# The third block's two attentions as a stage of their own: sums of the probabilities by a product with ones, and heads divided in place of probabilities

### What is the reference?

```python
def _L3_attn_ref(x, Wq, bq, Wk, bk, Wv, bv, Wo, bo):
    def proj(W, b):
        y = x @ W + b
        return y.reshape(B, S, H, Hd).transpose(0, 2, 1, 3)
    Q, K, V = (proj(Wq, bq), proj(Wk, bk), proj(Wv, bv))
    scale = 1.0 / np.sqrt(Hd).astype(np.float32)
    scores = jnp.einsum('bhqd,bhkd->bhqk', Q, K) * scale
    attn = jax.nn.softmax(scores, axis=-1)
    out = jnp.einsum('bhqk,bhkd->bhqd', attn, V)
    out = out.transpose(0, 2, 1, 3).reshape(B, S, D)
    return out @ Wo + bo
```

### What was edited?

The two attentions of the last block call a stage written out for them. Probabilities are left undivided. A product with ones (128 x 32) makes each head's sums of exponentials, repeated on the 32 partitions of the head, in the other half of the bank of the heads; DVE takes the reciprocal of that half (128 x 256) and multiplies the heads by it. The exponentials no longer accumulate sums. One reduction takes both halves' maxima of a head. The four heads' products with the values are issued next to each other, key half by key half, after both pairs' scores and for the item before; each head writes 32 partitions of PSUM. Projections stand between the two pairs of scores, and the output product is that of two items back. Turned probabilities get eight buffers in place of two, values four in place of two. All items are written out in place of hardware loops.

```diff
@@ -282,6 +282,234 @@
+def attention_of_fours(core, name, w_dram, src_t, res, scale, layer, transfers):
+
+    nc, NB, G, hs = core.nc, BATCH, 2, 32
+    N = G * NB
+    first_pair, last_pair = ((0, 0), (1, 2)), ((2, 1), (3, 3))
...
+        v = [sb(f"v{i}", [P, 2, P]) for i in range(4)]
+        probs = [[sb(f"probs{i}_{j}", [P, 2, SEQ]) for j in range(4)] for i in range(2)]
+        probs_t = [[sb(f"probs_t{i}_{j}", [P, 2 * SEQ]) for j in range(4)] for i in range(2)]
+        heads_t, inverse, ones = sb("heads_t", [P, SEQ]), sb("inverse", [P, SEQ]), sb("ones", [P, hs])
+        neg_max = sb("neg_max", [P, 4, 2])
+        qk_p, v_p, out_p, heads_p = core.banks[0], core.banks[1], core.banks[2], core.banks[3]
+        scores_p, turned_p = core.banks[4:6], core.banks[6:8]
...
+                def scores(b, pair):
+                    pe.wait_ge(qk_ready, b + 1)
+                    for n, j in pair:
+                        reached(pe, exp_done, 4 * b + n - 1)
+                        rows = slice(64 * (j // 2), 64 * (j // 2 + 1))
+                        for t in range(2):
+                            last = nc.tensor.matmul(scores_p[n % 2][:, t * SEQ:(t + 1) * SEQ],
+                                                    qk[b % 2][rows, tile_of(2 * (j % 2) + t)], qk[b % 2][rows, 2 * SEQ:],
+                                                    start=True, stop=True)
+                        last.then_inc(scores_ready, 1)
+
+                def turn(k, pair):
+                    for n, j in pair:
+                        pe.wait_ge(exp_done, 4 * k + n + 1)
+                        reached(pe, probs_t_ready, 4 * k + n - 1)
+                        for at in range(4):
+                            last = nc.tensor.transpose(turned_p[n % 2][:, tile_of(at)],
+                                                       probs[k % 2][j][:, at % 2, tile_of(at // 2)], core.ident[:])
+                        last.then_inc(probs_turned, 1)
+
+                def weigh(k):
+                    pe.wait_ge(v_ready, k + 1)
+                    pe.wait_ge(probs_t_ready, 4 * k + 4)
+                    reached(pe, heads_ready, k)
+                    for kt in range(2):
+                        for j in range(4):
+                            of_head = slice(hs * j, hs * (j + 1))
+                            nc.tensor.matmul(heads_p[of_head, 0:SEQ], v[k % 4][:, kt, of_head],
+                                             probs_t[k % 2][j][:, kt * SEQ:(kt + 1) * SEQ], start=kt == 0, stop=kt == 1)
+                    for kt in range(2):
+                        for j in range(4):
+                            of_head = slice(hs * j, hs * (j + 1))
+                            ins = nc.tensor.matmul(heads_p[of_head, SEQ:], ones[:],
+                                                   probs_t[k % 2][j][:, kt * SEQ:(kt + 1) * SEQ], start=kt == 0, stop=kt == 1)
+                            if kt == 1:
+                                ins.then_inc(heads_done, 1)
+
+                def output(k):
+                    pe.wait_ge(heads_ready, k + 1)
+                    reached(pe, added, k)
+                    for t in range(2):
+                        last = nc.tensor.matmul(out_p[:, tile_of(t)], heads_t[:, tile_of(t)], w[k // NB][:, 3 * P:4 * P],
+                                                start=True, stop=True)
+                    last.then_inc(out_ready, 1)
+
+                for a in range(2):
+                    project_qk(a)
+                    project_v(a)
+                scores(0, first_pair)
+                scores(0, last_pair)
+                project_qk(2)
+                scores(1, first_pair)
+                scores(1, last_pair)
+                pe.wait_ge(ones_ready, 1)
+                for k in range(N + 2):
+                    if k < N:
+                        turn(k, first_pair)
+                    if k > 1:
+                        output(k - 2)
+                    if k + 2 < N:
+                        scores(k + 2, first_pair)
+                    if k + 3 < N:
+                        project_qk(k + 3)
+                    if k + 2 < N:
+                        project_v(k + 2)
+                    if k < N:
+                        turn(k, last_pair)
+                    if k + 2 < N:
+                        scores(k + 2, last_pair)
+                    if 0 < k <= N:
+                        weigh(k - 1)
+
+            @block.scalar
+            def _(act):
+                def copy_probs(k, pair):
+                    for n, j in pair:
+                        act.wait_ge(probs_turned, 4 * k + n + 1)
+                        nc.scalar.activation(probs_t[k % 2][j][:], turned_p[n % 2][:], ACT.Copy).then_inc(probs_t_ready, 1)
+
+                def exps(b, pair):
+                    for n, j in pair:
+                        act.wait_ge(max_ready, 4 * b + n + 1)
+                        for t in range(2):
+                            last = nc.scalar.activation(probs[b % 2][j][:, t, :], scores_p[n % 2][:, t * SEQ:(t + 1) * SEQ],
+                                                        ACT.Exp, bias=neg_max[:, j, t:t + 1])
+                        last.then_inc(exp_done, 1)
+
+                for b in range(2):
+                    exps(b, first_pair)
+                    exps(b, last_pair)
+                for k in range(N):
+                    for pair in (first_pair, last_pair):
+                        copy_probs(k, pair)
+                        if k + 2 < N:
+                            exps(k + 2, pair)
+
+            @block.vector
+            def _(dve):
...
+                def maxima(b, pair):
+                    for n, j in pair:
+                        dve.wait_ge(scores_ready, 4 * b + n + 1)
+                        nc.vector.tensor_reduce(neg_max[:, j, :], scores_p[n % 2][:].rearrange("p (t k) -> p t k", t=2), AX,
+                                                ALU.max, negate=True).then_inc(max_ready, 1)
+
+                def divide_heads(k):
+                    dve.wait_ge(heads_done, 4 * k + 4)
+                    nc.vector.reciprocal(inverse[:], heads_p[:, SEQ:]).then_inc(inverse_ready, 1)
+                    dve.wait_ge(inverse_ready, k + 1)
+                    nc.vector.tensor_tensor(heads_t[:], heads_p[:, 0:SEQ], inverse[:], ALU.mult).then_inc(heads_ready, 1)
+
...
+                nc.vector.memset(ones[:], 1.0).then_inc(ones_ready, 1)
+                for a in range(2):
+                    biased_qk(a)
+                    biased_v(a)
+                for b in range(2):
+                    maxima(b, first_pair)
+                    maxima(b, last_pair)
+                    if b == 0:
+                        biased_qk(2)
+                for k in range(N + 2):
+                    if k > 1:
+                        add_output(k - 2)
+                    if k + 2 < N:
+                        maxima(k + 2, first_pair)
+                    if k + 3 < N:
+                        biased_qk(k + 3)
+                    if k + 2 < N:
+                        biased_v(k + 2)
+                        maxima(k + 2, last_pair)
+                    if 0 < k <= N:
+                        divide_heads(k - 1)
@@ -2340,11 +2568,11 @@
             add_row(core, res, bo3[:])
             y3 = block3.enter_context(nc.sbuf_tensor("y3", [P, 2 * TILES, D], F32))
 
-            attention(core, "a3", t["a3"], xn_t, res, groups=2, heads=4, scale=8 ** -0.5, biased=True,
-                      transfers=(lambda sem: send_rows(nc, rows3, places, sorted_rows, sem), 2 * TILES))
+            attention_of_fours(core, "a3", t["a3"], xn_t, res, 8 ** -0.5, 0,
+                               transfers=(lambda sem: send_rows(nc, rows3, places, sorted_rows, sem), 2 * TILES))
             feed_forward_of_chunks(core, "f3", t["f3"], sorted_rows, y_dram, 4, ACT.Gelu)
-            attention(core, "c3", t["a3"], xn_t, res, groups=2, heads=4, scale=8 ** -0.5, biased=True, layer=1,
-                      transfers=(lambda sem: fetch_rows(nc, y_dram, places, y3, sem), 2 * TILES))
+            attention_of_fours(core, "c3", t["a3"], xn_t, res, 8 ** -0.5, 1,
+                               transfers=(lambda sem: fetch_rows(nc, y_dram, places, y3, sem), 2 * TILES))
             add_shares(core, "g3", y3, shares, res)
         store(core, res, out)
 
```

More of the change, by code:

```diff
@@ L283, in _, with sb, reached, project_qk @@
                     last.then_inc(in_psum, 1)
+@as_stage
+def attention_of_fours(core, name, w_dram, src_t, res, scale, layer, transfers):
+    nc, NB, G, hs = core.nc, BATCH, 2, 32
+    N = G * NB
+    first_pair, last_pair = ((0, 0), (1, 2)), ((2, 1), (3, 3))
+    x_loaded = core.sems(name, *(f"x_loaded{i}" for i in range(4)))
+    w_loaded = core.sems(name, "w_loaded0", "w_loaded1")
+    (qk_projected, v_projected, qk_ready, v_ready, scores_ready, max_ready, exp_done, probs_turned, probs_t_ready,
+     heads_done, inverse_ready, heads_ready, out_ready, added, ones_ready, transferred) = core.sems(
```

(82 more changed lines are left out.)

### Where does the old version spend its time?

The page is one execution under the profiler, slowest core; times in us unless marked ns, Lnnn a source line. Parts: engine busy times, 40 slices in busy tenths (PEclk is TensorE's granted clock), DMA queues, the critical chain, the costliest instruction groups (busy, mean ns, idle before and its releaser), DMA issues. The chain is left out here.

```text
span 6215.7 us, 220892 instructions
## 1 busy us (share of the span) xinstructions
PE 5833.6 (94%) x79014; PEld 4209.6 (68%) x79014; DVE 4781.6 (77%) x12682; ACT 3821.1 (61%) x9573; POOL 2908.2 (47%) x4451
## 2 busy tenths in 40 slices
PE   6999979999997999999999999999999999699997
PEld 5777657777665666666666767666666766466665
DVE  5777537777667888888888888888888887587388
ACT  4777637776224666666666666666666666365365
POOL 0000010000002888888888888888888887310210
PEclk9999979999998999999999999999999999699899
DMA  1000001110002434343343334334333443001300
GB/s 37 31 30 30 31 21 35 35 34 25 10 9 77 119 96 102 93 124 94 100 117 98 100 98 117 97 97 118 98 95 101 114 104 87 29 26 32 90 28 24
DMA packets 297462, 435.52 MB, mean 70 GB/s; under 512 B 56750, under 2 KB 139966, under 8 KB 296318
## 3 DMA queue, kind: packets, MB, share of 16 engines
q1 hardware_dynamic: 280958, 405.64, 24.3%
q0 software_dynamic: 7936, 24.28, 1.3%
q10 hardware_dynamic: 8448, 4.20, 0.2%
HBM read 256.81 MB, written 111.28 MB: 59 GB/s over the span
## 5 line engine op out<-in xcount | busy, mean ns | idle before, releaser
L856 POOL TENSOR_TENSOR l_rot<-l_rot,l_by_sin 128x512 f32<-128x512 f32 x768 | 961.2, 1274 | 68.3 <-DVE l_by_sin L1278 68.1
L877 POOL TENSOR_TENSOR l_rot<-l_rot,l_norms 128x512 f32<-128x512 f32 x768 | 776.4, 1042 | 43.2 <-POOL l_norms L872 42.9
L1137 ACT ACTIVATE l_squares<-bank 128x512 f32<-128x512 f32 x768 | 445.8, 597 | 548.2 <-PE bank L935 548.2
L935 PE MATMUL bank<-w_w,l_x 128*128 (+1 forms) x1536 | 755.5, 614 | 18.7 <-DVE l_by_sin L1278 11.0
L1274 DVE TENSOR_TENSOR l_rot<-bank,l_cos 128x512 f32<-128x512 f32 x768 | 522.4, 680 | 219.4 <-ACT l_squares L1137 218.2
L380 POOL DMA_DIRECT2D a_w<-in_a x23 | 13.0, 567 | 1331.9 <-PE bank L452 1208.7
L514 ACT ACTIVATE a_probs<-bank,a_neg_max 128x256 f32<-128x256 f32 x792 | 364.4, 472 | 277.1 <-DVE a_neg_max L572 277.1
L1278 DVE TENSOR_TENSOR l_by_sin<-bank,l_sin 128x512 f32<-128x512 f32 x768 | 521.8, 679 | 4.3 <-POOL l_rot L856 4.3
L1286 DVE TENSOR_REDUCE l_square_sums<-l_squares 128x8 f32<-128x512 f32 x768 | 472.3, 676 | 0.0
L949 PE MATMUL bank<-ident,l_rot 128*128 128x128 f32 x3072 | 432.5, 279 | 21.7 <-ACT l_v_rows L1143 20.4
L935 PEld LDWEIGHTS bank<-w_w,l_x 128*128 128x128 f32 x1536 | 260.3, 189 | 261.2 <-issue 242.8
(11 more groups left out here) (281 smaller groups left out, 13686.5 us busy)
## 6 DMA issues: line engine op xcount, KB each, us to landing
l_v<-l_values SPq DMA_DIRECT2D x768, 256.0 KB, 4.4
l_values<-l_v_rows SPq DMA_DIRECT2D x192, 512.0 KB, 2.8
a_x<-normed_t SPq DMA_DIRECT2D x320, 128.0 KB, 2.0
l_stage_rows<-inner SPq DMA_DIRECT2D x98, 128.0 KB, 4.4
w_w<-in_w SPq DMA_DIRECT2D x6, 2048.0 KB, 10.1
l_shifted_half<-inner SPq DMA_DIRECT2D x98, 63.5 KB
f_w<-in_f SPq DMA_DIRECT2D x9, 514.5 KB, 3.2
a_w<-in_a POOLq DMA_DIRECT2D x18, 256.0 KB, 2.9
```

Source lines behind the costliest of these rows:

```text
L856: nc.gpsimd.tensor_tensor(rot[s][n][:], rot[s][n][:], by_sin[n % 2][:], ALU.add).then_inc(summed, 1)
L877: nc.gpsimd.tensor_tensor(mine, mine, along(norms[s][:, 8 * n:8 * n + 8], HD), ALU.mult)\
L935: nc.tensor.matmul(rows_p[i][:], x[:, tile_of(i)], layer_w(layer, quad * QUAD, QUAD), start=True, stop=True).then_inc(rows_filled, 1)
L1137: nc.scalar.activation(squares[2 * a + i][:], rows_p[i][:], ACT.Square).then_inc(squared, 1)
```

### What were the times without the change?

| what | before |
|---|---|
| time, median of 3 runs | 6220.58 us (6220.08 to 6224.78) |
| profiled execution's own time, its span | 6217.32 us, 6215.7 us |
| busy share of the span: PE, DVE, ACT | 94%, 77%, 61% |
| first attention of the block (a), from its weight load to the next stage's first load | 5379.87 to 5719.84 us |
| its PE, DVE, ACT busy from 5400 to 5700 us | 283.76, 251.78, 183.96 us of 300; granted clock 0.97 |
| second attention (c), the same from 5870 to 6170 us | 283.92, 252.42, 184.58 us of 300; granted clock 0.97 |
| start of the first one: maxima of successive heads begin at | 5392.89, 5395.46, 5398.03 us |
| its first transposes of probabilities | 5411.3 us |
| granted clock from 5380 to 5400 us | 0.50 |

### What happened to the run time?

The edit hardly moved the run time (-0.27%).

The kernel after takes 6206.18 us (median of 11 runs, 6201.62 to 6208.44) where the kernel before takes 6223.82 us (11 runs, 6219.64 to 6225.57): a ratio of 0.9973, 95% interval 0.9963 to 0.9982. So it is faster by 17.6 us, about half of the 32 us that were forecast.

The account below looks back on a forecast made before the run. Each item was bound by a PE cycle of 9.2 us, including 1.4 us idle before the output product. 13 us from 64 items and 18 from the starts, ends cancelling, made about 31 us: 6188 us expected, between 6145 and 6255.

Parts of the forecast that it names:

- A new chain: In each attention item: the output product, now ahead of the scores, needs divided heads; PE idle 1.4 us before it.
- The reciprocal of 256 columns: On DVE, replacing about 3 us of divisions an item: 6.25 ns an element, so about 1.75 us for 256.
- Sixteen products would take as long as eight had: In the weighing: if four heads in different columns overlap as two did, sixteen products take about 1.85 us.
- The strongest way to the other side: Only two heads overlap in the weighing: it takes 3.7 us, the cycle 11 us, the kernel 6305 us; slower had chance 0.21.
- The item would take 9.2 us: New cycle of an attention item, from 9.40 us: saves 0.2 us on each of 64 items, 13 us.
- The sum's terms: Item cycle: weighing 2.0, reciprocal 1.75, product and signals 0.5, output 0.45, scores 1.07, projections 1.4, turning 0.97, scores 1.07 us.
- The start would gain 18 us: At each stage's start, heads went singly, 2.57 us each; two items in pairs without divisions save some 9 us a stage.
- Ends and tails cancel: At the stages' ends: no net gain or loss, stated without a sum.

### Why was the prediction half right?

**What the change gained, it gained at the start and the end of the two stages; in their items it lost.** The kernel is 17.6 us faster. The 28 items in the middle of a stage are longer than they were, 9.57 us each where they had been 9.41, with PE idle 1.40 us in each until the heads are divided. With only the surplus projections and scores at each stage's end put back, which the hardware loops had made beyond the last item, the kernel took 6220.52 us, 0.9994 of the kernel before (0.9985 to 1.0004): the gain was gone. With most of the slow start put back too it took 6231.5 us, 9 us slower than the kernel before. By the traces the way to the first turning gave 17 us in the two stages, what else lies outside the middle items 15 us, and the middle items took 9 back; some 5 us went ahead of the stages.

Point by point:

- *A new chain, reciprocal, product and output product ahead of the scores, would set the item's length, with PE idle in front of the output product.* Right: PE stands 1.40 us there in each item. With the output product moved behind the projections, all work kept, the item fell to 7.86 us and the kernel to 6110.27 us, 96 us below the change as made.
- *The reciprocal of 256 columns would take 1.75 us, by the slope between 8 and 32 columns.* Right: 1.76 us. With only 32 of the columns inverted it took 0.36 us and the item 8.16 us: 1.40 us less for both.
- *Sixteen products would take as long as eight had, if four heads overlap as two did.* Right: 1.86 us to the next turning, against 2.00 for two passes before. The strongest way to the other side, only two heads overlapping (3.7 us), didn't come. The Trainium skill, page TensorEngine Tiling (Array Packing), section Key Properties, says that tiles operate independently and can load weights and multiply in parallel; the trace agrees with its 0.89 us for eight products of 256 columns, where two on the full array take 0.97 us.
- *The item would take 9.2 us, 0.2 us less than before on each of 64 items, 13 us in all.* **This is the step that failed**: the item takes 9.57 us, 0.15 more than before. The sum's terms for weighing, reciprocal with the product behind it, output product, scores, projections, turning and scores were 2.0, 2.25, 0.45, 1.07, 1.4, 0.97 and 1.07, and the trace has 2.08, 2.27, 0.64, 1.07, 1.41, 0.97 and 1.12. The output product was the worst, 0.19 us: its 0.45 us were read where its weights could be loaded ahead and PE didn't stand. 0.35 us is a small error of a sum of eight terms, but the gain hung on a difference of 0.2 us, so 13 us of gain became a loss of 2 x 4.3 = 8.6 us (and 28 items of a stage run at that length, not 32).
- *The start would gain 18 us.* Right: from the first projection to the first turning 7.5 us in the first attention and 9.6 in the second, 17 in all. With work as long as the old divisions put back on DVE there, 4.6 of the 7.5 us came back. A second profile of the kernel before has 24.7 us there in place of 27.0, so the figure is good to some 2 us.
- *Ends and tails cancel.* **This failed too; the term was put at nothing without a sum.** Behind the first turning and outside the 28 items a stage gained 8.0 us in the first attention and 7.3 in the second. By place, 6.8 of the 8.0 lie in the first two items and 1.2 at the end, for work of the first two items now comes at the end. What is gone are three projections and two sets of scores beyond the last item, which the loops before made for nothing and the new stage doesn't. Put back alone they cost 14.3 us in all (a little of that is a lower clock at the end). Put back together with extra waits at the start they cost 7.4 us a stage at the end, and then the later work does cancel: 6.2 us more at the end than in the kernel before, 6.3 less in the first two items.
- *Nothing outside the stages moves.* Taken for granted, and not quite so: by these profiles some 5 us of the 22.6 that the two stages gained are missing ahead of them. The cause stays open.

So the forecast was 13 + 18 + 0 us, and it came out as -9, 17 and 15 us, less some 5 us ahead of the stages. That the time came out lower at all, and at about half the forecast, is in part luck: a term with the wrong sign, 22 us off, was made good for the most part by one that had been left out.

### What carries over to other kernels?

When work is taken off an engine and a shorter piece is put into a chain, find the instruction that will wait for the chain's end and give it other work to do first; here moving one output product took 96 us, 1.5%, off the kernel. A forecast that is a small difference of two long sums has no sign until the terms are good to a fraction of it, so price also what the matrix engine loses besides idling: here 0.31 us of the 1.71 that the wait was worth. And count the items at both ends of a software pipeline from the records: surplus work in a loop's last rounds costs time, here 14.3 us, and shows as a count, here 35 projections for 32 items. A longer pipeline moves work from the first items to the end, so the two are to be summed together.

### What did the runs show of the hardware that wasn't expected?

- Four products on 32 columns of the array each run side by side: eight float32 products of 256 columns in 0.89 us, 0.11 us each, where two such products on the full array take 0.97 us. In the kernel before, four such products of two heads took 1.00 us up to the next instruction.
- DVE's reciprocal is dear by the column: 353 ns for 32 columns and 1758 ns for 256, 6.3 ns each, while a product of 256 columns takes 0.42 us. Here each sum stands on 32 partitions, so 1024 different sums cost the 1758 ns of 256 columns.
- A wait of PE for its weights costs more than PE's idle time tells: 1.40 us idle of PE, 1.63 us of its weight load, and 1.71 us of the item when the wait was gone.
